# A drain behind each TensorE stage carries the stage's signal

## The chip, the cores and the metric

The kernel runs on one core of one Trainium2 chip. The metric is device time in microseconds (us), the median of the runs.

## The reference

A tower of a recommendation model, for 512 samples with 26 embedding rows of 64 each and 256 dense features. All matrix work is in float32.

```python
x = layer_norm(dense_t @ Wd.T, gd, bd)
y = layer_norm(einsum('bnd,ed->bne', sparse_t, Ws), gs, bs)
y = einsum('bne,pn->bep', y, Wsi)
y = swapaxes(layer_norm(y, gsi, bsi), 1, 2)          # 32 rows of 128 a sample
T = concatenate([x[:, None, :], y], axis=1)
Z = einsum('bnd,bmd->bnm', T, T)
z = layer_norm(Z[:, TRIL_I, TRIL_J] @ Wl.T, gl, bl)[:, :384]   # the other 128 are masked
h = maximum(concatenate([z, dense_t], 1) @ W_top1 + b_top1, 0)
h = maximum(h @ W_top2 + b_top2, 0)
out = h @ W_top3
```

## The kernel before

The samples are worked through in 4 groups of 128, and a group's embedding rows come in by indirect DMA from GpSimd, in pairs of 128-row tiles. Four tiles (a quad) are transposed on TensorE and multiplied by a spread matrix, which gives each row's variance; VectorE scales the rows by it. TensorE then combines the rows of 16 samples into a PSUM bank, projects the copy of that bank, and, once VectorE has normalised it, forms the gram products in halves of 8 samples. The gram entries are restacked by DMA and go through the flat layer and three layers of the tower. The order of each engine's work is written out by hand as a table of ticks, and the engines meet only in semaphores. Each of the stages that the diff touches ends in one increment, for which a copy on ScalarE, an operation on VectorE, or the next gather of GpSimd waits.

Of the kernel before, what the change touches and what calls it, by code (L numbers as in the profile page):

```python
# [118 lines left out]
def wait_if_any(eng, semaphore, value):  # L119

    if value > 0:
        eng.wait_ge(semaphore, value)

def dlrm_tower(nc, t):
    ctx = ExitStack()
    with ctx:
# [6 lines left out]
        def sem(name):  # L134
            return ctx.enter_context(nc.semaphore(name))
# [107 lines left out]
        t_done = sem("t_done")  # L243
        wc_done = sem("wc_done")
        m_done = sem("m_done")
        v_done = sem("v_done")
        c_done = sem("c_done")
        y_done = sem("y_done")
        z_done = sem("z_done")
        f_done = sem("f_done")  # L250
        tz_done = sem("tz_done")
        m1_done = sem("m1_done")
        m2_done = sem("m2_done")
        m3_done = sem("m3_done")
# [60 lines left out]
        def f_bank(g):  # L315
            return PF if g < NG - 1 else PY[0][:, :, :].rearrange("p b c -> p (b c)")
# [91 lines left out]
        def _(pe):  # L408
            def transposes(i):

                for half in range(2):
                    pe.wait_ge(gathered[2 * i + half], 32)
                    if half == 0:

                        wait_if_any(pe, multiplied, i + 1 - NTU)
                    mm = pe.transpose(TU[i % NTU][:, P * half:P * half + P],  # L416
                                      emb[:, 4 * i + 2 * half:4 * i + 2 * half + 2, :].rearrange("p t d -> p (t d)"), ident)
                mm.then_inc(t_done, 1)

            def spread_products(i):  # L420

                pe.wait_ge(embT_ready, i + 1)
                for half in range(2):
                    mm = pe.matmul(TU[i % NTU][:, QUAD + P * half:QUAD + P * half + P],  # L424
                                   embT[:, i % 2, P * half:P * half + P], mbd[:, :], start=True, stop=True)
                mm.then_inc(v_done, 1)

            def combine(step):
                g, j = divmod(step, PAIRS)

                pe.wait_ge(scaled, (g * PAIRS + j) // 2 + 1)
                if g == 0:
                    pe.wait_ge(wbd_ready, j + 1)
                of = emb[:, 2 * (g * PAIRS + j):2 * (g * PAIRS + j) + 2, :].rearrange("p t d -> p (t d)")
                for c, col, n, at in pieces(j):
                    m = BLOCKS * g + c
                    first = j == FIRST_PAIR[c]
                    if first:

                        wait_if_any(pe, cs_ready, m + 1 - NPC)  # L440
                    mm = pe.matmul(PC[m % NPC][:, :, :].rearrange("p b c -> p (b c)")[:, col:col + n], of,  # L441
                                   wbd[:, :, :].rearrange("p b c -> p (b c)")[:, at:at + n],
                                   start=first, stop=col + n == QS * PR, skip_group_check=True)
                    if j == LAST_PAIR[c]:
                        mm.then_inc(c_done, 1)

            def project(m):

                pe.wait_ge(cs_ready, m + 1)

                wait_if_any(pe, T_ready, 2 * m)
                if m == 0:
                    pe.wait_ge(bias_ready, 1)
                    pe.wait_ge(wg_ready, 1)
                for half in range(2):
                    at = slice(D * half, D * half + D)
                    pe.matmul(PY[half][:, :, :].rearrange("p b c -> p (b c)"), bias_l[at, :],  # L457
                              bias_r[at, :, :].rearrange("p b c -> p (b c)"),
                              start=True, stop=False, skip_group_check=True)
                for half in range(2):  # L460
                    at = slice(D * half, D * half + D)
                    mm = pe.matmul(PY[half][:, :, :].rearrange("p b c -> p (b c)"), wg[at, :],  # L462
                                   cs[at, m % 2, :, :].rearrange("p b c -> p (b c)"),
                                   start=False, stop=True, skip_group_check=True)
                mm.then_inc(y_done, 1)

            def gram_products(m, half):

                pe.wait_ge(T_ready, 2 * m + half + 1)
                if m % BLOCKS == 0 and half == 0:  # L470
                    pe.wait_ge(xcol_ready, m // BLOCKS + 1)
                wait_if_any(pe, gram_ready, 2 * m + half)
                at = QS // 2 * (2 * (m % BLOCKS) + half)
                for b in range(SLOTS):
                    for h in range(2):
                        of = T[:, at + 2 * b + h, :]
                        mm = pe.matmul(PZ[2 * PR * h:2 * PR * h + 2 * PR, ITEMS * b:ITEMS * (b + 1)],  # L477
                                       of[:, 0:2 * PR], of, start=True, stop=True)
                mm.then_inc(z_done, 1)

            def flat_layer(g, k):
                if k == 0:

                    pe.wait_ge(merged, g + 1)
                    pe.wait_ge(zx_xs_ready, g + 1)
                    if g < NG - 1:
                        wait_if_any(pe, y_ready, g)
                    if g == 0:
                        pe.wait_ge(wl5_ready, 1)
                        pe.wait_ge(wl_ready, KC)  # L490
                if k < KC:
                    pe.matmul(f_bank(g)[:, :], zm[g % 2][:, k, :, :].rearrange("p a b -> p (a b)"), wl[:, k, :],  # L492
                              start=(k == 0), stop=False)
                else:
                    pe.wait_ge(linear_ready, g + 1)
                    pe.matmul(f_bank(g)[:, :], zx[g % 2][0:ROWS_X, :, :].rearrange("p a b -> p (a b)"), wl5[0:ROWS_X, :],
                              start=False, stop=True).then_inc(f_done, 1)

            def z_transposes(g):
                pe.wait_ge(znorm_ready, g + 1)  # L500
                for c in range(KEPT // P):
                    mm = pe.transpose(f_bank(g)[:, P * c:P * c + P], znorm[:, P * c:P * c + P], ident)
                mm.then_inc(tz_done, 1)

            def mlp1(g, m):
                pe.wait_ge(zT_ready, g + 1)
                for c in (3, 4, 0, 1, 2):
                    rhs = zT[:, c, :] if c < 3 else denseT[:, c - 3, GROUP * g:GROUP * (g + 1)]
                    mm = pe.matmul(layer1(g, m), w1[:, c, P * m:P * m + P], rhs, start=(c == 3), stop=(c == 2))  # L509
                mm.then_inc(m1_done, 1)  # L510

            def mlp1_dense(g, m):
                for c in (3, 4):
# [3 lines left out]
            def mlp1_rest(g, m):  # L517
                pe.wait_ge(zT_ready, g + 1)
                for c in range(3):
                    mm = pe.matmul(layer1(g, m), w1[:, c, P * m:P * m + P], zT[:, c, :], start=False, stop=(c == 2))  # L520
                mm.then_inc(m1_done, 1)

            def mlp2(g):
                if g < NG - 1:
                    pe.wait_ge(h1_ready, (g + 1) * (H1 // P))
                    for m in range(H2 // P):
                        for c in range(H1 // P):
                            mm = pe.matmul(layer2(g, m), w2[:, c, P * m:P * m + P], h1[:, c, :],
                                           start=(c == 0), stop=(c == H1 // P - 1))
                else:  # L530
                    pe.wait_ge(y_ready, g)
                    for c in range(H1 // P):
                        pe.wait_ge(h1_ready, g * (H1 // P) + c + 1)
                        for m in range(H2 // P):
                            mm = pe.matmul(layer2(g, m), w2[:, c, P * m:P * m + P], h1[:, c, :],
                                           start=(c == 0), stop=(c == H1 // P - 1))
                mm.then_inc(m2_done, 1)

            def mlp3(g):
                pe.wait_ge(h2_ready, g + 1)  # L540
                for c in range(H2 // P):
                    mm = pe.matmul(layer3(g), w3[:, c:c + 1], h2[:, c, :],
                                   start=(c == 0), stop=(c == H2 // P - 1))
                mm.then_inc(m3_done, 1)

            def bias_sums():

# [46 lines left out]
            for tick in range(END):  # L594
# [26 lines left out]
                for i in quads_at(tick, -16):  # L621
                    transposes(i)
# [547 lines left out]
```

## Time and profile before

| what | value |
| --- | --- |
| median of 3 runs | 226.46 us (225.91 to 228.22) |
| profiled execution, time | 224.92 us |
| profiled execution, span | 223.1 us |
| mean granted TensorE clock | 0.847 |
| TensorE matmul (PE) busy | 162.7 us, 73%, 1221 instructions |
| TensorE weight load (PEld) busy | 116.9 us, 52% |
| VectorE (DVE) busy | 120.9 us, 54% |
| GpSimd (POOL) busy | 108.0 us, 48% |
| ScalarE (ACT) busy | 76.6 us, 34% |

```text
span 223.1 us, 3366 instructions
## 1 busy us (share of the span) xinstructions
PE 162.7 (73%) x1221; PEld 116.9 (52%) x1221; DVE 120.9 (54%) x326; ACT 76.6 (34%) x222; POOL 108.0 (48%) x139
## 2 busy tenths in 40 slices
PE   0644730897795828609991998599878999998985
PEld 0632430553762615308560878384557887577574
DVE  2642440780675724908871737376765597676310
ACT  2032101430533413205330625254343564364152
POOL 3778774675566674742576265536565000352000
PEclk9985585599587967965898599979996999999999
DMA  6495111011011010320101012301011120000000
GB/s 198 123 372 198 24 27 22 19 32 24 12 24 28 18 29 18 76 63 0 24 18 31 3 24 62 77 12 26 18 24 24 29 52 21 0 4 0 0 0 3
DMA packets 9730, 9.78 MB, mean 44 GB/s; under 512 B 3665, under 2 KB 7377, under 8 KB 9458
## 3 DMA queue, kind: packets, MB, share of 16 engines
q1 hardware_dynamic: 5954, 5.18, 7.6%
q0 software_dynamic: 3328, 3.41, 6.8%
q10 hardware_dynamic: 432, 0.97, 1.3%
q8 instruction: 10, 0.16, 0.3%
q14 instruction: 6, 0.05, 0.1%
HBM read 7.98 MB, written 0.00 MB: 36 GB/s over the span
## 4 chain that ended last, share of the span: by engine, by line
PE 43%; another core or an unknown queue 22%; DVE 13%; ACT 9%; issue 9%; DMA 2%; ACTq 0%
PE pz L477 7%; PE pc L441 7%; PE py L462 5%; PE pf L509 4%; PE tu L424 4%; DVE y_ms L982 3%; PE pf L492 3%; DMA denseT<-denseT_dram 2%; PE tu L416 2%; DVE T L991 2%; PE py L492 2%; PE pf L565 2%; ACT gram L723 2%; PE py L457 2%
## 5 line engine op out<-in xcount | busy, mean ns | idle before, releaser
L376 POOL DMA_INDIRECT emb<-tables_dram,rows_at x104 | 99.9, 961 | 65.2 <-PE tu L416 26.9
L477 PE MATMUL pz<-T 128*64 128x67 f32 x512 | 26.4, 252 | 22.6 <-ACT gram L723 11.2
L477 PEld LDWEIGHTS pz<-T 128*64 128x64 f32 x512 | 21.5, 158 | 32.4 <-issue 26.0
L424 PE MATMUL tu<-mbd,embT 128*128 128x128 f32 x104 | 20.5, 327 | 19.5 <-ACT embT L697 17.4
L441 PE MATMUL pc<-wbd,emb 128*128 128x192 f32 (+4 forms) x128 | 31.9, 366 | 0.9 <-DVE emb L976 0.5
L441 PEld LDWEIGHTS pc<-wbd,emb 128*128 128x128 f32 x128 | 21.9, 221 | 17.3 <-issue 14.8
L424 PEld LDWEIGHTS tu<-mbd,embT 128*128 128x128 f32 x104 | 17.8, 231 | 24.2 <-ACT embT L697 18.6
L723 ACT ACTIVATE gram<-pz 128x268 f32<-128x268 f32 x32 | 12.4, 388 | 52.4 <-remote 41.8
L982 DVE TENSOR_REDUCE y_ms<-ysq 128x16 f32<-128x512 f32 x32 | 20.4, 680 | 14.0 <-ACT ysq L712 13.2
L962 DVE TENSOR_TENSOR prod<-tu,emb 128x256 f32<-128x256 f32 x26 | 10.9, 419 | 23.7 <-remote 21.1
L991 DVE TENSOR_TENSOR T<-py,y_r 128x512 f32<-128x512 f32 x32 | 20.6, 688 | 0.5
L462 PE MATMUL py<-cs,wg 64*128 64x512 f32 x64 | 19.4, 689 | 0.0
L712 ACT ACTIVATE ysq<-py 128x512 f32<-128x512 f32 x32 | 17.3, 595 | 4.4 <-PE py L462 2.7
L973 DVE RECIPROCAL u_r<-u_sd 128x4 f32<-128x4 f32 x26 | 4.5, 174 | 24.8 <-ACT u_sd L702 19.5
L401 POOL COPY z<-gram 32x128 f32<-32x128 f32 x16 | 4.6, 286 | 22.9 <-ACT gram L723 22.2
L416 PE MATMUL tu<-proj_w,emb 128*128 128x128 f32 x52 | 12.5, 321 | 2.4 <-issue 2.1
L697 ACT ACTIVATE embT<-tu 128x256 f32<-128x256 f32 x26 | 9.9, 381 | 11.6 <-remote 6.9
L707 ACT ACTIVATE cs<-pc 128x512 f32<-128x512 f32 x16 | 9.5, 592 | 7.7 <-PE pc L441 6.4
L976 DVE TENSOR_TENSOR emb<-emb,u_r 128x256 f32<-128x256 f32 x26 | 11.1, 426 | 0.9
L492 PE MATMUL pf<-wl,zm 128*128 128x512 f32 x24 | 11.5, 597 | 0.0
L965 DVE TENSOR_REDUCE u_sum<-prod 128x4 f32<-128x256 f32 x26 | 10.9, 420 | 0.9
L702 ACT ACTIVATE u_sd<-u_ms 128x4 f32<-128x4 f32 x26 | 5.4, 207 | 15.5 <-DVE u_ms L968 9.2
(140 smaller groups left out, 212.2 us busy)
## 6 DMA issues: line engine op xcount, KB each, us to landing
emb<-tables_dram,rows_at POOLq DMA_INDIRECT x104
z<-gram SPq DMA_DIRECT2D x48, 32.0 KB
w<-w_dram SPq DMA_DIRECT2D x1, 1280.0 KB
wl<-wl_dram SPq DMA_DIRECT2D x1, 1024.0 KB
denseT<-denseT_dram ACTq DMA_DIRECT2D x1, 512.0 KB, 5.3
w<-w_dram SPq DMA_DIRECT2D x1, 512.0 KB
comb_w<-comb_w_dram ACTq DMA_DIRECT2D x1, 311.0 KB, 3.2
sel<-sel_dram SPq DMA_DIRECT2D x1, 240.0 KB, 5.4
```

The source lines that it names most:

```text
L376: pool.indirect_dma_start(emb[:, 2 * pair + half, :], None, t["tables"], bass.IndirectOffsetOnAxis(ap=rows_at[:, 2 * g + half, j:j + 1], a ...
L416: mm = pe.transpose(TU[i % NTU][:, P * half:P * half + P], emb[:, 4 * i + 2 * half:4 * i + 2 * half + 2, :].rearrange("p t d -> p (t d)"), ...
L424: mm = pe.matmul(TU[i % NTU][:, QUAD + P * half:QUAD + P * half + P], embT[:, i % 2, P * half:P * half + P], mbd[:, :], start=True, stop=True)
L441: mm = pe.matmul(PC[m % NPC][:, :, :].rearrange("p b c -> p (b c)")[:, col:col + n], of, wbd[:, :, :].rearrange("p b c -> p (b c)")[:, at: ...
L462: mm = pe.matmul(PY[half][:, :, :].rearrange("p b c -> p (b c)"), wg[at, :], cs[at, m % 2, :, :].rearrange("p b c -> p (b c)"), start=Fals ...
L477: mm = pe.matmul(PZ[2 * PR * h:2 * PR * h + 2 * PR, ITEMS * b:ITEMS * (b + 1)], of[:, 0:2 * PR], of, start=True, stop=True)
L492: pe.matmul(f_bank(g)[:, :], zm[g % 2][:, k, :, :].rearrange("p a b -> p (a b)"), wl[:, k, :], start=(k == 0), stop=False)
L712: act.activation(ysq[:, half, :, :], PY[half][:, :, :], ACT.Square, scale=float(PR) ** -0.5).then_inc(ysq_ready, 1)
L723: act.activation(gram[:, g % 2, :, SLOTS * q:SLOTS * (q + 1)], PZv, ACT.Copy).then_inc(gram_ready, 1)
L976: dve.tensor_tensor(rows, rows, u_r[:, i % 2, :].unsqueeze(2).to_broadcast([P, 4, D]), ALU.mult).then_inc(scaled, 1)
L982: dve.tensor_reduce(y_ms[:, m % 2, half, :], ysq[:, half, :, :], AX_X, ALU.add).then_inc(y_ms_ready, 1)
L991: dve.tensor_tensor(to, PY[half][:, :, :].rearrange("p (b s) c -> p b s c", s=2), y_r[:, m % 2, half, :].rearrange("p (b s) -> p b s", s=2 ...
```

## The change

The last matmul of ten kinds of stage no longer carries the semaphore increment. A drain instruction is put on TensorE's queue behind it and carries it. The setup stages (their semaphores are sc_done, wc_done, m_done, x_done, xt_done, xs_done and w5_done) stay as they were.

```diff
@@ transposes(i)
-                mm.then_inc(t_done, 1)
+                pe.drain(fusable=False).then_inc(t_done, 1)
@@ spread_products(i)
-                mm.then_inc(v_done, 1)
+                pe.drain(fusable=False).then_inc(v_done, 1)
@@ combine(step)
                     if j == LAST_PAIR[c]:
-                        mm.then_inc(c_done, 1)
+                        pe.drain(fusable=False).then_inc(c_done, 1)
@@ project(m)
-                mm.then_inc(y_done, 1)
+                pe.drain(fusable=False).then_inc(y_done, 1)
@@ gram_products(m, half)
-                mm.then_inc(z_done, 1)
+                pe.drain(fusable=False).then_inc(z_done, 1)
@@ flat_layer(g, k), its last matmul
-                              start=False, stop=True).then_inc(f_done, 1)
+                              start=False, stop=True)
+                    pe.drain(fusable=False).then_inc(f_done, 1)
@@ z_transposes(g)
-                mm.then_inc(tz_done, 1)
+                pe.drain(fusable=False).then_inc(tz_done, 1)
@@ mlp1(g, m) and mlp1_rest(g, m)
-                mm.then_inc(m1_done, 1)
+                pe.drain(fusable=False).then_inc(m1_done, 1)
@@ mlp2(g)
-                mm.then_inc(m2_done, 1)
+                pe.drain(fusable=False).then_inc(m2_done, 1)
@@ mlp3(g)
-                mm.then_inc(m3_done, 1)
+                pe.drain(fusable=False).then_inc(m3_done, 1)
```

## Rows read from the trace of the kernel before

**Rows 1.** Costliest groups: operation, shapes, count; busy us, mean ns; idle before, releaser.
```profile
L477 PE MATMUL pz<-T 128*64 128x67 f32 x512 | 26.4, 252 | 22.6 <-ACT gram L723 11.2
L424 PE MATMUL tu<-mbd,embT 128*128 128x128 f32 x104 | 20.5, 327 | 19.5 <-ACT embT L697 17.4
```

**Rows 2.** The chain that ended last, 111 to 117 us: start, length, what.
```profile
111.50 0.62 PE pz L477 x16
112.12 0.52 PE pc L441 x2
...
115.30 0.62 PE pz L477 x16
115.92 0.32 PE py L457 x2
```

**Rows 3.** The chain that ended last: shares of the span by engine.
```profile
PE 43%; another core or an unknown queue 22%; DVE 13%; ACT 9%; issue 9%; DMA 2%; ACTq 0%
```

More of the change, by code:

```diff
@@ L520, in mlp1_rest @@
                     mm = pe.matmul(layer1(g, m), w1[:, c, P * m:P * m + P], zT[:, c, :], start=False, stop=(c == 2))
-                mm.then_inc(m1_done, 1)
+                pe.drain(fusable=False).then_inc(m1_done, 1)
             def mlp2(g):
```

## The prediction

> TensorE bounds the kernel where the change acts: the chain of waits gives it 43% of the span, with another 22% waiting on queues the profile does not name [rows 3]. In the steady stretch its stages follow one another without a gap: the combine step starts where the gram stage ends, and that pattern repeats [rows 2].
>
> The change removes no work. By the code it adds 148 drains: 26 transposes, 26 spread products, 16 combines, 16 projections, 32 gram stages, and 32 of the flat layer and the tower. No later matmul should start until the drain has seen the last one end, so at each drain the overlap between two stages is lost. Sixteen gram matmuls in a row take 0.62 us, 39 ns each [rows 2], while one alone lasts 252 ns [rows 1]; the difference, 0.21 us, is my estimate of what a drain exposes. All 148 together make 31 us, an upper bound, because many drains stand ahead of an idle time: TensorE already waits 22.6 us ahead of gram matmuls and 19.5 us ahead of spread products [rows 1], and there a bubble is hidden. Counting only TensorE's 43% of the chain [rows 3] leaves 64 drains, 13.5 us; some of that is absorbed by waits for the copies and gathers, so I take 11 us. The result is 226.5 + 11 = 237.5 us, with a range of 229 to 249.
>
> The strongest way to the other side: the sequencer passes a drain in some tens of nanoseconds and TensorE's idle time takes in the rest, so that the stretches set by copies and DMA stay as they are and the time remains 226.5 us.
>
> I give faster by over 1% a chance of 0.04, within 1% 0.10, slower by over 1% 0.86.

## The result, and the profile after

| kernel | median | runs | ratio to before, 95% interval |
| --- | --- | --- | --- |
| before | 225.96 us | 10 | |
| after | 275.48 us | 10 | 1.205 (1.179 to 1.231) |

The kernel is 49.5 us slower, 0.33 us for each of the 148 drains. The ratios in this document leave disturbed runs out, so they need not be the quotient of the medians; by the ratio of 1.205 the loss is some 46 us.

The page of the kernel after, its length, its first line of busy time and its chain of waits (PEld is TensorE's weight load; a q marks the sequencer, and a drain's time is shown there):

```profile
span 275.3 us, 3514 instructions
PE 192.6 (70%) x1221; PEld 127.0 (46%) x1221; DVE 121.4 (44%) x326; ACT 78.4 (28%) x222; POOL 108.2 (39%) x139
...
issue 40%; PEld 33%; PEldq 16%; ACT 3%; DVE 3%; DMA 2%; PE 1%; ACTq 0%
```

The 148 further instructions are the drains. The chain no longer runs through matmuls (43% before, [rows 3]) but through issue time, weight loads and the drains' own wait: TensorE stands between its stages. The steady stretch shows it, as pieces of the chain, start and length in us, from one gram stage to the projection behind it:

```profile
139.10 0.23 PEld pz L477 x4
139.32 0.02 PEldq L479
139.35 0.33 PEld pz L477 x11
139.68 0.95 issue
140.63 0.05 PEldq L122
140.69 0.03 issue
140.71 0.13 PEld py L457 x2
```

Before, the projection took over from the gram stage at once ([rows 2], 115.30 + 0.62 = 115.92). Here 0.95 us pass in which nothing is issued. The groups of the kernel after by line (busy us, mean ns, then the idle time ahead of them and what ended it):

```profile
L477 PE MATMUL pz<-T 128*64 128x67 f32 x512 | 25.1, 246 | 5.9 <-issue 5.1 <-ACT gram L724 0.6 <-DVE T L992 0.2
L424 PE MATMUL tu<-mbd,embT 128*128 128x128 f32 x104 | 21.7, 345 | 3.2 <-ACT embT L698 1.8 <-issue 1.2
...
L457 PE MATMUL py<-bias_r,bias_l 64*128 64x512 bf16 x32 | 7.6, 462 | 21.2 <-issue 21.2
```

TensorE's waits ahead of gram matmuls and spread products fell, from 22.6 and 19.5 us [rows 1] to 5.9 and 3.2. But the matmuls that follow a drained stage got new ones: the first matmuls of the projection wait 21.2 us, 0.3 before, released by nothing but TensorE's own issue. The combine step waits 19.8 us (0.9 before) and the transposes 16.4 (2.4 before).

Two further readings. Over all 148 drains the step from a stage's last matmul to the next matmul, start to start, rose in the median from 0.11 to 0.51 us behind spread products and from 0.15 to 0.59 us behind gram stages. And 23 drains ended over 0.2 us later than the modelled end of their last matmul, 44.1 us in all and 8.4 us the longest; 14 of these, with 27.1 us, stand behind gram stages.

### The profile page after: what moved, and what is told of

Same layout as the page of the kernel before. It is cut to its first block, busy times and chain, and to the rows that moved or that the text cites. A ratio compares the mean times of both kernels' runs of the same rounds, so it can differ in the third digit from the quotient of the medians.

```text
span 275.3 us, 3514 instructions
## 1 busy us (share of the span) xinstructions
PE 192.6 (70%) x1221; PEld 127.0 (46%) x1221; DVE 121.4 (44%) x326; ACT 78.4 (28%) x222; POOL 108.2 (39%) x139
## 4 chain that ended last, share of the span: by engine, by line
issue 40%; PEld 33%; PEldq 16%; ACT 3%; DVE 3%; DMA 2%; PE 1%; ACTq 0%
PEld tu L424 7%; PEld pc L441 7%; PEld pz L477 6%; PEld pf L510 5%; PEldq L479 5%; PEldq L418 2%; DMA denseT<-denseT_dram 2%; PEldq L426 2%; PEld pf L492 2%; PEld tu L416 2%; PEldq L498 2%; PEldq L511 1%; PE pf L566 1%; PEld pf L529 1%; PEldq L445 1%
## 5 line engine op out<-in xcount | busy, mean ns | idle before, releaser
L441 PE MATMUL pc<-wbd,emb 128*128 128x192 f32 (+4 forms) x128 | 40.8, 425 | 19.8 <-issue 17.1
L441 PEld LDWEIGHTS pc<-wbd,emb 128*128 128x128 f32 x128 | 25.9, 246 | 45.5 <-issue 41.7
L983 DVE TENSOR_REDUCE y_ms<-ysq 128x16 f32<-128x512 f32 x32 | 20.5, 681 | 29.6 <-ACT ysq L713 28.5
L477 PE MATMUL pz<-T 128*64 128x67 f32 x512 | 25.1, 246 | 5.9 <-issue 5.1
L477 PEld LDWEIGHTS pz<-T 128*64 128x64 f32 x512 | 20.9, 153 | 16.4 <-issue 14.0
L416 PE MATMUL tu<-proj_w,emb 128*128 128x128 f32 x52 | 13.6, 353 | 16.4 <-issue 16.4
L424 PE MATMUL tu<-mbd,embT 128*128 128x128 f32 x104 | 21.7, 345 | 3.2 <-ACT embT L698 1.8
L424 PEld LDWEIGHTS tu<-mbd,embT 128*128 128x128 f32 x104 | 20.0, 255 | 7.5 <-issue 5.3
L462 PE MATMUL py<-cs,wg 64*128 64x512 f32 x64 | 22.9, 792 | 0.0
L457 PE MATMUL py<-bias_r,bias_l 64*128 64x512 bf16 x32 | 7.6, 462 | 21.2 <-issue 21.2
L416 PEld LDWEIGHTS tu<-proj_w,emb 128*128 128x128 f32 x52 | 6.4, 169 | 21.7 <-issue 21.7
L492 PE MATMUL pf<-wl,zm 128*128 128x512 f32 x24 | 13.1, 664 | 0.5 <-issue 0.2
L457 PEld LDWEIGHTS py<-bias_r,bias_l 64*128 64x128 bf16 x32 | 2.0, 96 | 23.5 <-issue 23.5
```

What stands on the lines that cost most here:

```text
L416: mm = pe.transpose(TU[i % NTU][:, P * half:P * half + P], emb[:, 4 * i + 2 * half:4 * i + 2 * half + 2, :].rearrange("p t d -> p (t d)"), ...
L983: dve.tensor_reduce(y_ms[:, m % 2, half, :], ysq[:, half, :, :], AX_X, ALU.add).then_inc(y_ms_ready, 1)
```

## The experiments

The first theory (A) was that of the prediction with a larger price: a drain empties the array, so the overlap of two stages is lost. Its rivals were that the signal, the semaphore increment of a stage, comes later (B), and that the drain instruction is dear by itself (C). The four kernels below ran beside the kernel before at 224.05 us.

**The increment back on the matmul, the drain behind it without one**, at all stages:

```diff
-                pe.drain(fusable=False).then_inc(t_done, 1)
+                mm.then_inc(t_done, 1)
+                pe.drain(fusable=False)
```

> Every stage's last matmul carries the increment again, as in the kernel before, and the drain stays behind it without one. Theory A (the drain holds back TensorE's next stage until the last one has left the array, so the overlap of two stages is lost 148 times): the signal is early again but the overlap is still lost, 268 to 276 us. Theory B (the time is lost because the signal comes later, and each loop between the engines repeats the delay): 226 to 232 us.

Measured: 274.69 us, ratio 1.226 (1.214 to 1.238). The signal is as early as before and the whole loss stays, so B falls.

**No drain; TensorE waits for its own increment**, at all stages:

```diff
+            def signal(mm, semaphore):
+                signalled[semaphore.name] = signalled.get(semaphore.name, 0) + 1
+                mm.then_inc(semaphore, 1)
+                pe.wait_ge(semaphore, signalled[semaphore.name])
...
-                mm.then_inc(t_done, 1)
+                signal(mm, t_done)
```

> No drain at all: the last matmul carries the increment and TensorE itself then waits for that count before its next stage. Theory A (lost overlap, whatever instruction causes it): 262 to 282 us. Theory C (the drain instruction itself is dear, some 0.3 us each): the wait is cheap, under 240 us.

Measured: 266.17 us, ratio 1.190 (1.181 to 1.199). Some 42 of the 50 us come without any drain, so C can account for the remaining 8 at most.

**Two drains in place of one:**

```diff
+                pe.drain(fusable=False)
                 pe.drain(fusable=False).then_inc(t_done, 1)
```

> Two drains behind each of the 148 stages, the second with the increment. Theory A: the second finds the array empty and costs no more than the 51 to 75 ns in which the trace of after passes a wait that is already met, 148 times: 276 to 288 us. Theory C (a fixed cost of each drain): the rise of 49.5 us doubles, to some 325 us.

Measured: 283.17 us (276.65 to 285.95), 59.1 us over the kernel before, where one drain cost 49.5. By these medians the second costs 9.6 us, 0.065 us each, far from a second 49.5: a drain that finds TensorE idle is cheap.

**The drain behind the 32 gram stages alone:**

```diff
-                mm.then_inc(z_done, 1)
+                pe.drain(fusable=False).then_inc(z_done, 1)
```

> Only the 32 gram stages have the drain, the other 116 signal as before. From the last matmul of a gram stage to the next one the median went from 0.15 to 0.59 us in the two traces. Theory A with nothing absorbed by TensorE's waits: 32 times 0.43 us, 237 to 242 us. If TensorE's waits ahead of gram matmuls and spread products absorb most of it, as the prediction assumed, 226 to 232 us.

Measured: 253.68 us, ratio 1.133 (1.120 to 1.147). This is 29.6 us over the kernel before, 0.93 us for a drain, and theory A fell here: an emptied array of 0.43 us gives 13.8. The timeline of this kernel shows what is missing (start and length in us; in brackets the idle time before, and what ended it):

```profile
100.05 0.69 PE L477 MATMUL pz<-T 128*64 128x67 f32 x16
...
100.85 0.95 POOL L376 DMA_INDIRECT emb<-tables_dram,rows_at  x1 [0.30 <-issue]
...
107.11 0.95 POOL L376 DMA_INDIRECT emb<-tables_dram,rows_at  x1 [0.31 <-issue]
110.06 0.39 ACT L723 ACTIVATE gram<-pz 128x268 f32<-128x268 f32 x1 [10.21 <-PEq L479]
110.20 0.13 PEld L457 LDWEIGHTS py<-bias_r,bias_l 64*128 64x128 bf16 x2 [9.60 <-issue]
```

The gram matmuls end at 100.7 us. The drain ends at 110.0, and only then do ScalarE's copy and TensorE's next stage begin. Meanwhile GpSimd issues gathers. The kernel before has the same delay, in its timeline of 91 to 101 us:

```profile
91.48 0.69 PE L477 MATMUL pz<-T 128*64 128x67 f32 x16 [0.42 <-issue]
...
92.17 0.39 PE L457 MATMUL py<-bias_r,bias_l 64*128 64x512 bf16 x2
...
92.39 1.04 PE L462 MATMUL py<-cs,wg 64*128 64x512 f32 x4
...
93.67 0.59 PE L441 MATMUL pc<-wbd,emb 128*128 128x192 f32 x2 [0.24 <-DVE emb L976]
...
96.88 0.94 POOL L376 DMA_INDIRECT emb<-tables_dram,rows_at  x1 [0.30 <-issue]
100.23 0.39 ACT L723 ACTIVATE gram<-pz 128x268 f32<-128x268 f32 x1 [8.73 <-remote]
...
100.77 0.49 PE L477 MATMUL pz<-T 128*64 128x67 f32 x4 [6.50 <-ACT gram L723]
```

The copy waits 8 us for matmuls that ended at 92.2 us, and the page calls the releaser "remote" because no instruction ended near the release. The trace's records of increments give the reason: that of the gram stage came at 100.20 us and that of the projection behind it, which takes over 1 us by itself, at 100.28. Both stages were done; their increments were held back. There TensorE went on issuing, two stages more, and only then stood idle, for 6.50 us. With a drain it stands still at once. All such delays of 0.5 us and more, in each trace, are of stages that ended in the time of the gathers: before, the last gather ends at 171.1 us, and no recorded increment of a stage that ends after it is late.

This gave theory H: while GpSimd gathers, TensorE's increments are held back, and a drain turns each such time into a standstill. The 0.95 us of the steady stretch further up are of this kind: that increment is on record at 140.54 us, 0.72 us after the modelled end of the gram matmuls.

How much such standstill the drains add is less than it seems, as the kernel before also runs out of work. In the trace of the kernel before, TensorE stood idle for at least 38.5 us while an increment of its own was over 0.2 us late, in that of the kernel after for 44.3 us. With the drain behind gram stages alone, 17 drains were held for 45.3 us in all, and the kernel lost 29.6.

The theory was put to the test without gathers, with and without the drains. These kernels leave the lookup out: SyncE brings as many rows, consecutive ones of the tables, so their output is not the tower's.

```diff
+            def load(pairs):
...
+                for pair in pairs:
+                    if pair % 2 == 0:
+                        wait_if_any(sp, t_done, pair // 2 + 1 - QUADS_AHEAD)
+                    for half in range(2):
+                        of = 2 * pair + half
+                        sp.dma_start(emb[:, of, :], t["tables"][P * of:P * of + P, :]).then_inc(gathered[pair], 16)
...
-            for g in range(NG - 1):
+            for g, pairs in enumerate((range(6, 30), range(30, 44), range(44, STEPS))):
+                load(pairs)
                 stack(g, slice(0, NB))
...
-            gather(range(6, STEPS))
```

**Plain DMAs, no drains:**

> The kernel before, in which the 104 lookups of embedding rows by GpSimd's indirect DMAs are left out: plain DMAs of SyncE bring as many rows of the same size, one after the other in the tables, into the same tiles and under the same waits. In the traces TensorE's increments come up to 9 us after the end of their matmuls while the gathers run, and at once after the last gather. Theory H (GpSimd's gathers hold the increments back): no increment is late any more and the time falls, to 185 to 215 us. If something else holds them back (the restacking DMAs, the order of the work): they stay late, 218 to 235 us.

**Plain DMAs, with the 148 drains:**

> The kernel after with the same plain DMAs in place of GpSimd's gathers. Theory H (the greater part of the 49.5 us comes from drains that stand still while an increment is held back): only the emptied array is left, 148 times the 0.19 to 0.25 us that the tails of the traces show, 28 to 37 us over the kernel with plain DMAs and no drains. Theory A alone (0.33 us at each drain, with or without gathers): 46 to 52 us over it.

Measured, beside the kernel before at 222.73 us: 182.75 us without drains, ratio 0.821 (0.816 to 0.827), and 210.39 us with them, ratio 0.946 (0.940 to 0.952). Without drains the time is 2 us below the range of H. The drains cost 27.6 us here, just under its range, 0.19 us each. From the page with plain DMAs and no drains, and three of its groups:

```profile
span 181.5 us, 3366 instructions
PE 149.4 (82%) x1221; PEld 105.9 (58%) x1221; DVE 119.6 (66%) x326; ACT 76.1 (42%) x222; POOL 8.1 (4%) x35
...
PE 50%; DVE 22%; SPq 12%; ACT 6%; DMA 5%; issue 3%; ACTq 0%
```

```profile
L487 PE MATMUL pz<-T 128*64 128x67 f32 x512 | 22.2, 228 | 6.8 <-DVE T L1001 6.2 <-ACT gram L733 0.6
L434 PE MATMUL tu<-mbd,embT 128*128 128x128 f32 x104 | 18.2, 302 | 3.2 <-ACT embT L707 3.2
L733 ACT ACTIVATE gram<-pz 128x268 f32<-128x268 f32 x32 | 12.4, 386 | 12.4 <-PE pz L487 12.1
```

The 22% of an unknown queue [rows 3] have left the chain, and with them most of TensorE's waits ahead of gram matmuls and spread products (22.6 and 19.5 us in [rows 1]). All 32 increments of the gram stages are in the record, each 14 to 26 ns after the modelled end. With the drains, the same view of the gram stage's drain (least, median and most ns), first with plain DMAs and then of the kernel with gathers and gram drains alone:

```profile
L489 PEldq DRAIN  x32: 486/638/698, 39.7 to 184.8; - x32
```

```profile
L479 PEldq DRAIN  x32: 638/1173/9944, 54.3 to 229.0; - x32
```

A drain's time begins when the sequencer reaches it, ahead of its last matmuls, so the 0.64 us are mostly the stage itself. The 9.9 us are the wait shown above; with plain DMAs none is longer than 0.7 us, and no drain of any stage ends over 0.2 us behind its matmuls. From the page with plain DMAs and drains:

```profile
span 208.3 us, 3514 instructions
PE 165.0 (79%) x1221; PEld 108.6 (52%) x1221; DVE 120.3 (58%) x326; ACT 77.8 (37%) x222; POOL 8.1 (4%) x35
```

Here the steps from a stage's last matmul to the next matmul grew by 32.6 us over the 148 drains, 0.22 us each, against the 27.6 us that the kernel lost. TensorE's matmul time grew by 15.6 us (149.4 to 165.0), with gathers by 29.9 (162.7 to 192.6).

## Why the prediction was right and wrong

It forecast 237.5 us (229 to 249), slower, and 275.48 us were measured.

- **The direction, and that no work goes away.** Right: 148 drains were added, and the chain went from matmuls to issue time.
- **The price of one emptied array, 0.21 us.** About right on the average, in part by luck. With the gathers replaced by plain DMAs the 148 drains cost 27.6 us, 0.19 us each, near the 31 us that the prediction took for an upper bound. There the step from a stage's last matmul to the next matmul grew by 0.22 us on average, but by 0.15 us behind projections and 0.39 us behind spread products (medians); the 0.21 us were read from gram matmuls alone, where it grew by 0.30. In the stretch behind the last gather, counted from the 818th of the 1221 matmuls to the last, the time went from 48.9 to 59.1 us with 43 drains, 0.24 us each. With plain DMAs the same stretch went from 48.9 to 59.0 us. The price has parts that the prediction did not see: the first weight load behind spread products began 0.27 us before the end of the last matmul (median) and begins 0.20 us after it with a drain, and waits that the sequencer passed meanwhile now follow one another (the next weight load began 74 ns after the last matmul where no recorded wait stood between, 198 ns where one did, medians). The Trainium skill, in "TensorE: Matmul & The Clock Gate", section "Step-by-step: what each phase is for", says that TensorE pulls weight loads ahead of running matmuls; the 0.27 us agree, and a drain ends that.
- **That the array is emptied.** Right. With plain DMAs the drains' increments came 33 to 42 ns behind the modelled end of the stage, and no weight load began sooner than 73 ns behind it. The Trainium skill, in "PSUM — Partial Sum Buffer", section "Engine vs sequencer instructions", says that a drain waits until the engine is fully idle; the trace agrees. The Trainium skill also says there that the increment belongs on the matmul; 225.96 against 275.48 us is the price of the other way here.
- **That only 64 of 148 drains count, the rest being hidden in TensorE's idle time.** This step failed; it took the 31 us down to 11. The idle time ahead of gram matmuls and spread products was no slack: it fell from 22.6 and 19.5 to 6.8 and 3.2 us when the gathers were replaced by plain DMAs, so it was mostly time in which the semaphore increments of finished stages were held back. A bubble does not shorten that. Where no increment is held, nearly all is paid: the steps behind the 148 drains grew by 32.6 us and the kernel by 27.6, so that waits took in some 5 us and not 20.
- **The 22% of the chain on queues without a name, which the sum left out.** This omission failed as well. They were TensorE's own increments, held back while GpSimd gathers: with plain DMAs in their place the share left the chain and the time fell from 222.73 to 182.75 us. In that time the kernel before first went on with other stages; with drains TensorE stands still at once. Drains behind the 32 gram stages alone cost 29.6 us, where 32 emptied arrays at 0.19 us would be 6.

So the main cause of the 49.5 us is that TensorE may no longer run on past a stage's end, and it has two parts. Emptying the array 148 times is 27.6 us, as measured where no increment is held. The other 21.9 us, by subtraction (some 18 by the ratio of 1.205), appear only with the gathers. In the trace after, 23 drains stood for 44.1 us over held increments, 27.1 us of it behind gram stages. But little of that is new: while an increment was late, TensorE stood idle for at least 38.5 us before the change, as it ran out of other work, and for 44.3 us after it, 6 us more. So the 21.9 us are not such standstill alone, and how they divide stays open.

That the signal itself comes later is no cause: with the increment back on the matmul and the drain kept, the kernel took 274.69 us. The drain instruction itself is little: a wait of TensorE for its own increment in its place took 266.17 us, and a second drain behind each added 9.6 us.

The clock is the open rival for the 21.9 us; the 27.6 us need no slower one (0.944 without drains and 0.959 with them, with plain DMAs). TensorE's mean granted clock fell from 0.847 to 0.802 in the profiled runs: 68 us of the span before and 109 us after were at 1.2 GHz, the lower of its two levels. In one standstill of the kernel after, TensorE was idle from 94 to 99 us and the granted clock went from 1.00 to 0.50. What these 41 us more cost can only be estimated. With the increment on the matmul and the drain kept, one run took 278.36 us at a clock of 0.790, and two took 271.63 and 274.47 us at 0.861 and 0.862, where some 41 us fewer were at 1.2 GHz: 4 to 7 us. TensorE's matmul time allows more: it grew by 29.9 us, and by 15.6 with plain DMAs, so that 14 us of its growth go with the gathers.

## What to carry to other kernels

Leave the increment on the last matmul: a barrier in TensorE's queue costs an emptied array each time, 0.2 us here, and takes away its freedom to run on while a signal is on its way. Before counting idle time as slack that will absorb a bubble, find what ends it; here it was for the most part a delay of the engine's own signals, which a bubble does not shorten. And a large share of the chain put down to an unknown queue belongs in the sum: look for consumers that start long after their producer's modelled end.

## What the runs showed of the hardware

TensorE's semaphore increments can come long after their matmuls, up to 10.3 us in these traces, and delays of 0.5 us and more were all of stages that ended before the last of GpSimd's indirect DMAs had. The longest, before the change, is of spread products that ended at 29.00 us; their increment is on record at 39.28, 2.8 us after the gather ahead of it had ended. With plain DMAs of the same rows' size from SyncE, every increment of a gram stage came within 26 ns and the kernel took 182.75 us against 222.73. Which part of a gather holds them back, and why gram stages are held most, no run here shows. The traces with gathers also lack some records of increments (30 of the 32 of the gram stages are there before the change), those with plain DMAs none; whether the recording has a part in the delay, no run here shows either. A drain waits for a held increment too: with the increment on the matmul and the drain behind it, one increment came 6.78 us after its matmul's end and the drain ended 0.03 us after it, and so did the drains of 19 of the 21 other increments on record that came over 0.2 us late.
